# Attention and feed-forward in one program: a new order of the first loads and splits, and no border between the two stages

## The chip, the core and the metric

The kernel runs on one core of a Trainium2 chip. The metric is device time of one execution in microseconds (us). Five engines work side by side, each through its own list of instructions in order, and meet at semaphores: TensorE (PE; PEld is its weight load), VectorE (DVE), ScalarE (ACT), GpSimd (POOL) and SyncE (SP). SP, and at some places ScalarE, also issues DMA transfers: a wait in front of an issue holds everything that stands behind it in that engine's list.

## The reference

Sixteen batches of x (256 channels x 512 positions) go through attention with 16 heads of 16 channels, then through a gated feed-forward net (FFN) with 512 inputs and 2048 hidden channels whose weights are made ternary in groups of 64; x is added at the end.

```
Q, K, V = (einsum('oc,bct->bto', W, x) for W in (Wq, Wk, Wv))      # 16 heads of 16
att = (Q K^T / 4 + b) * m + (1 - m) * -1e30                        # m: mask of the keys
y = softmax(att) V, as [batch, 256, 512]
wq = w + (clip(round(w / s), -1, 1) * s - w), s = mean|w| of 64    # in bf16, both weights
h = silu(y Wgate^T) * (y Wup^T)
out = x + (h / sqrt(mean(h^2) + eps)) Wproj^T
```

## The kernel before

**Precision.** Products run in fp32r. A factor is split into a lead (the value rounded to fp32r) and a rest (value minus lead), and two or three products are added: `xh`, `xl` for x, `w_h`, `w_l` for the transposed weights, `parts` (for batch 0 `first_h`, `first_l`, which lie in the memory of `probs`) for Q and K, `yh`, `yl` for y, `hh`, `hl` for h.

**Attention.** A batch is four groups of four heads; a group is eight units. In a unit TensorE makes two score banks for the row maxima (line 833, operands `qk`), VectorE reduces each (line 637), and two groups later TensorE makes the scores again with the maximum as an extra row of the operand (line 806), ScalarE takes the exponential (line 532), and TensorE multiplies by V (line 843, "values"). The banks are a ring of seven in PSUM, used in a fixed order; a use waits until its bank was read. Between units stand turns from a table (`TURNS`): projection of the next batch's Q, K and V, transposes of maxima and of y.

**How the operand gets together.** `qk` of a batch is filled by DMA: K and Q rows from a scratch tensor in DRAM, `parts_d` (`load_side`, lines 293 and 294), bias rows from `bias_d` (`load_bias`, line 299), maxima (`load_max`, line 323) and constant rows (line 272). The first maximum of a group waits for `qkx_in` of that group, the first score for `max_in`. Halves 0 and 2 of batch 0 (first half of Q and of K, stored by `store_first`, line 284) feed groups 0 and 1; halves 1 and 3 feed groups 2 and 3.

**Start.** SP issues x, then Wq, Wk, Wv, masks, constant rows, the next batch's x, the first FFN weights to be made ternary, and then the loads of batch 0. TensorE waits for all three weights (one semaphore counting to 48) and transposes them (line 714); ScalarE makes `w_h` (line 495), VectorE `w_l` (line 586) with the bias rows between; GpSimd splits x (lines 420, 422). Then TensorE projects Q and K (line 723) and V (line 732).

**FFN.** Pairs of batches, 16 hidden tiles each: gate and up (line 1166, 16 matmuls), ScalarE's Silu (line 1024), VectorE's `h` and `hl`, ScalarE's `hh`, and one tile later the product with the output weights (line 1152, 8 matmuls, "out matmuls"). In the first pair the weights are also cast into place, by VectorE, GpSimd and ScalarE.

**The border.** Each stage is a `Block` of its own. After the last values TensorE transposes the last batch's y (line 742), VectorE normalises it (lines 646, 648: the four "y tiles"), SP stores it, and all engines meet before any starts the FFN.

## Time and profile before

| | us |
|---|---|
| median of 3 runs (1609.28 to 1614.15) | 1611.53 |
| the profiled execution | 1609.68 |
| its span, first to last instruction | 1607.8 |
| mean granted TensorE clock, share of full | 0.989 |

The span falls into the start (to about 60 us), the steady batches of attention (to 875), a tail of attention in which no maxima are left (to 897) and the FFN (to the end). In the tables of instructions a row gives the start, how long the merged instructions took from the first's start to the last's end, their number, and in brackets how long the engine had stood idle and what ended that. "issue" there is time for which the profile shows no releaser, for example while ScalarE issues DMAs. The granted clock is a share of 2.4 GHz: 0.50 is the level of 1.2 GHz. Matmul ends are modelled.

### The profile page before, as it was taken

To read this page: it belongs to the slowest core of one execution; us is meant where nothing else is said; L and a number is where in the kernel's file an instruction comes from. 1 tells how busy PE (TensorE), PEld (TensorE's weight loads), DVE (VectorE), ACT (ScalarE), POOL (GpSimd) and SP (SyncE) were. 2 spreads that over 40 slices of the span, in tenths; PEclk is the share of its full clock that TensorE was granted. 3 is DMA by queue.
4 is the path that set the end of the run, shared out by engine and by line. 5 is a ranking of instruction groups with operands and counts; after the bars stand their busy time and mean duration, and the time that the engine had idled before them with its cause. 6 is when DMAs were issued, how large, how long until landed. Compare 5 with 4: busy or idle time off the path is not lost. (4 is left out here: it accounts for less than half of the span.)

```text
span 1607.8 us, 24697 instructions
## 1 busy us (share of the span) xinstructions
PE 1562.0 (97%) x8332; PEld 971.4 (60%) x8332; DVE 1002.2 (62%) x1709; ACT 947.0 (59%) x1858; POOL 672.4 (42%) x696
## 2 busy tenths in 40 slices
PE   5899999999999999999999899999999999999998
PEld 4444444444444444444443688888888888888886
DVE  5888898899888988898899522323232322222242
ACT  2587778777877787778788543333333433333332
POOL 2544654465446544554435332424232332323222
PEclk8799999999999999999999999999999999999999
DMA  6555544564456445645475200201010010201010
GB/s 187 154 152 156 164 134 138 156 175 131 139 149 176 135 139 148 179 127 145 126 183 126 77 27 27 79 1 54 26 52 26 27 51 0 78 0 52 0 53 27
DMA packets 126872, 159.79 MB, mean 99 GB/s; under 512 B 39312, under 2 KB 64656, under 8 KB 126768
## 3 DMA queue, kind: packets, MB, share of 16 engines
q1 hardware_dynamic: 126224, 157.44, 34.9%
q8 instruction: 54, 0.88, 0.2%
q10 hardware_dynamic: 544, 1.05, 0.2%
q14 instruction: 50, 0.41, 0.1%
HBM read 94.14 MB, written 56.69 MB: 94 GB/s over the span
## 5 line engine op out<-in xcount | busy, mean ns | idle before, releaser
L637 DVE TENSOR_REDUCE neg_max<-ring 128x1 f32<-128x512 f32 x1024 | 648.1, 684 | 88.1 <-PE ring L833 88.0
L532 ACT ACTIVATE probs<-ring 128x512 f32<-128x512 f32 x1024 | 558.0, 597 | 160.6 <-PE ring L806 155.7
L982 POOL TENSOR_TENSOR ssq<-ssq,sq 128x512 f32<-128x512 f32 x119 | 166.6, 1400 | 443.2 <-ACT sq L1032 443.2
L1080 DVE TENSOR_TENSOR h<-up_ps,silu 128x512 f32<-128x512 f32 x128 | 88.6, 692 | 404.1 <-PE up_ps L1166 326.0
L843 PE MATMUL av_ps<-probs,vx 128*32 128x512 f32 x2048 | 274.5, 608 | 2.3 <-ACT probs L532 2.3
L1030 ACT ACTIVATE hh<-h 128x512 fp32r<-128x512 f32 x128 | 81.0, 633 | 249.5 <-DVE h L1080 249.5
L833 PE MATMUL ring<-qk_even 50*128 50x512 f32 x512 | 198.2, 475 | 13.2 <-DMA qk_even<-parts_d 10.6
L833 PE MATMUL ring<-qk_odd 50*128 50x512 f32 x512 | 199.2, 457 | 3.7 <-DVE neg_max L637 0.9
L1166 PE MATMUL gate_ps<-yh,wgu 128*128 128x512 f32 x512 | 199.3, 389 | 2.3 <-PEq L111 2.3
L1166 PE MATMUL gate_ps<-yl,wgu 128*128 128x512 f32 x512 | 199.2, 389 | 0.0
L1166 PE MATMUL up_ps<-yh,wgu 128*128 128x512 f32 x512 | 199.2, 389 | 0.0
L1166 PE MATMUL up_ps<-yl,wgu 128*128 128x512 f32 x512 | 199.2, 389 | 0.0
L1152 PE MATMUL out_ps<-wp,hh 128*128 128x512 f32 x508 | 198.4, 391 | 0.0
L1152 PE MATMUL out_ps<-wp,hl 128*128 128x512 f32 x508 | 197.7, 389 | 0.0
L806 PE MATMUL ring<-qk_even 52*128 52x512 f32 x512 | 186.0, 456 | 7.0 <-DMA qk_even<-max_p 5.0
L1024 ACT ACTIVATE silu<-gate_ps 128x512 f32<-128x512 f32 x128 | 76.7, 599 | 190.9 <-PE gate_ps L1166 190.9
L806 PE MATMUL ring<-qk_odd 52*128 52x512 f32 x512 | 181.2, 450 | 3.2 <-DVE neg_max L637 1.4
L833 PEld LDWEIGHTS ring<-qk_even 50*128 50x128 f32 x512 | 85.1, 192 | 142.6 <-ACT probs L532 97.9
L833 PEld LDWEIGHTS ring<-qk_odd 50*128 50x128 f32 x512 | 85.0, 184 | 136.3 <-ACT probs L532 104.1
L1084 DVE TENSOR_TENSOR hl<-h,hh 128x512 fp32r<-128x512 f32 x128 | 88.7, 693 | 88.0 <-ACT hh L1030 88.0
L432 POOL CAST parts<-qk_f 128x512 fp32r<-128x512 f32 x60 | 36.6, 610 | 226.8 <-DVE qk_f L611 131.3
L1166 PEld LDWEIGHTS gate_ps<-yh,wgu 128*128 128x128 f32 x512 | 96.1, 188 | 22.5 <-issue 2.5
(104 smaller groups left out, 2220.2 us busy)
## 6 DMA issues: line engine op xcount, KB each, us to landing
parts_d<-parts SPq DMA_DIRECT2D x116, 256.0 KB
qk_even<-parts_d SPq DMA_DIRECT2D x128, 128.0 KB
qk_odd<-parts_d SPq DMA_DIRECT2D x128, 128.0 KB
xs<-in_x_dram SPq DMA_DIRECT2D x16, 512.0 KB, 3.8
wf<-in_L_ffn_w_gate_up_dram SPq DMA_DIRECT2D x32, 256.0 KB, 2.8
qk_even<-parts_d SPq DMA_DIRECT2D x128, 64.0 KB
qk_odd<-parts_d SPq DMA_DIRECT2D x128, 64.0 KB
y_d<-y_s SPq DMA_DIRECT2D x16, 512.0 KB, 3.9
```

Source lines behind the costliest of these rows:

```text
L532: act.activation(probs[:, k, 2 * half + odd, :], bank[:, :], ACT.Exp).then_inc(exp_done, 1)
L637: dve.tensor_reduce(out=neg_max[:, par, c:c + 1], in_=bank[:, :], axis=AX.X, op=ALU.max, negate=True).then_inc(max_done, 1)
L806: pe.matmul(ring[BANK[batch, ("sc", unit, odd)]][:, :], qk[gpar][rows, 1, pair, P * k:P * k + P], qk[gpar][rows, 0, pair, :], start=True, ...
L833: pe.matmul(ring[BANK[batch, what]][:, :], qk[par][rows, 0, pair, P * q:P * q + P], qk[par][rows, 1, pair, :], start=True, stop=True).then ...
L843: last = pe.matmul(av_ps[32 * h:32 * h + 32, :], vx[:, par, k, GH * g + h, :], probs[:, k, h, :], start=(k == 0), stop=(k == TT - 1), tile ...
L982: pool.tensor_tensor(ssq[:, par, :], ssq[:, par, :], sq[:, f % 2, :], ALU.add).then_inc(ssq_done, 1)
L1024: act.activation(silu[:, f % 2, :], gate_ps[f % 2][:, :], ACT.Silu).then_inc(silu_done, 1)
L1030: act.activation(hh[:, f % 2, :], h[:, f % 2, :], ACT.Copy).then_inc(hh_done, 1)
L1080: dve.tensor_tensor(h[:, f % 2, :], up_ps[f % 2][:, :], silu[:, f % 2, :], ALU.mult).then_inc(h_done, 1)
L1084: dve.tensor_tensor(hl[:, f % 2, :], h[:, f % 2, :], hh[:, f % 2, :], ALU.subtract).then_inc(hl_done, 1)
L1152: last = pe.matmul(out_ps[i][:, :], part[:, f % 2, P * i:P * i + P], wp[:, f, :], start=(f == 0 and part is hh), stop=(f == FT - 1 and par ...
L1166: last = pe.matmul(bank[f % 2][:, :], wgu[:, f, side, k, :], part[par][:, k, :], start=(k == 0 and part is yh), stop=(k == KT - 1 and part ...
```

## The change

Two parts. At the start: SP loads Wq, then x, then Wk and Wv, with a semaphore for each weight; the first x is split by ScalarE (`xh`) and VectorE (`xl`); `w_l` of Wk goes ahead of the bias rows and `w_l` of Wv behind the first copy of K; GpSimd fills `vx` with its constants and takes the rests of the first Q; each half has a semaphore of its own; ScalarE issues the bias rows of group 0 and the first maxima; SP loads group 1 ahead of the stores of halves 1 and 3, and the bias rows of groups 1 to 3 behind them. At the border: one `Block` holds both stages, the PSUM banks are shared, and the last transposes and y tiles stand inside the FFN's first tile, with waits where the FFN writes over memory of attention. Most of the diff is indentation and is left out.

```diff
-            sp.dma_start(xs[:, :, :], x[0].rearrange("(k p) t -> p k t", p=P)).then_inc(x_in, 16)
             for i, w in enumerate((wq, wk, wv)):
-                sp.dma_start(w_nat[:, i, :, :], w.rearrange("(k p) c -> p k c", p=P)).then_inc(weights_in, 16)
+            sp.dma_start(w_nat[:, i, :, :], w.rearrange("(k p) c -> p k c", p=P)).then_inc(weights_in[i], 16)
+            if i == 0:
+                sp.dma_start(xs[:, :, :], x[0].rearrange("(k p) t -> p k t", p=P)).then_inc(x_in, 16)
...
-            store_first(0, 1)
-            store_first(2, 2)
-            sp.wait_ge(bias_stored, 16)
-            load_bias(0, 0, 0)
+        store_first(0)
+        store_first(2)
             sp.wait_ge(first_out[0], 32)
             load_side(0, 0, 0)
             sp.wait_ge(first_out[2], 32)
             load_side(0, 1, 0)
-            store_first(1, 3)
-            store_first(3, 4)
-            load_bias(0, 0, 1)
             load_side(0, 0, 1)
             load_side(0, 1, 1)
-            load_bias(0, 0, 2)
-            load_bias(0, 0, 3)
+        store_first(1)
+        store_first(3)
+        for g in (1, 2, 3):
+            load_bias(sp, 0, 0, g)
...
-                if first:
-                    load_max(0, 0, 0)
...
-            split_x(0)
+        pool.memset(vx[:, :, :, :, DH:2 * DH], 0.0).then_inc(v_fill, 1)
+        pool.wait_ge(v_fill, 1)
+        pool.memset(vx[:, :, :, :, DH:DH + 1], 1.0).then_inc(v_fill, 1)
+        for i in range(2):
+            pool.wait_ge(first_lead, 2 * i + 1)
+            pool.wait_ge(first_copied, i + 1)
+            pool.tensor_tensor(first_l[i], first_f[i], first_h[i], ALU.subtract).then_inc(first_split[i], 1)
...
+        act.wait_ge(x_in, 16)
+        for k in range(CT):
+            act.activation(xh[:, k, :], xs[:, k, :], ACT.Copy).then_inc(x_lead, 1)
...
+            if i == 2:
+                act.wait_ge(bias_stored, 16)
+                load_bias(act, 0, 0, 0)
...
+                if batch == 0 and unit - 2 in turns and turns[unit - 2] == ("max", 0):
+                    load_max(act, 0, 0, 0)
...
+        for k in range(CT):
+            dve.wait_ge(x_lead, k + 1)
+            dve.tensor_tensor(xl[:, k, :], xs[:, k, :], xh[:, k, :], ALU.subtract).then_inc(x_split, 1)
             rest_of_w(0)
+        rest_of_w(1)
             dve.wait_ge(const_in, 32)
...
+            if i == 2:
+                rest_of_w(2)
+            dve.wait_ge(first_lead, n + 1)
+            dve.tensor_tensor(first_l[i], first_f[i], first_h[i], ALU.subtract).then_inc(first_split[i], 1)
-            dve.memset(vx[:, :, :, :, DH:2 * DH], 0.0).then_inc(v_fill, 1)
-            dve.wait_ge(v_fill, 1)
-            dve.memset(vx[:, :, :, :, DH:DH + 1], 1.0).then_inc(v_fill, 1)
...
-            for i in range(TT):
-                y_tile(NB - 1, i, ring[i])
...
-            pe.wait_ge(weights_in, 48)
             for i in range(3):
+            pe.wait_ge(weights_in[i], 16)
...
                     if t == EARLY:
+                        last_y.probs_free(pool)
...
+            if f == 10:
+                last_y.sums_free(act)
...
+                if first and f == 0:
+                    for i in range(TT):
+                        last_y.tile(dve, i)
...
+                if f == 0:
+                    last_y.done(pe)
                 wait(pe, hl_done, t + 1)
...
+                if first and f == 0:
+                    last_y.turns(pe)
```

`last_y` holds the waits and the work of the last y: `probs_free` waits for the last values, `sums_free` and `done` for the transposes and the y tiles, `turns` makes the 16 transposes, `tile` one y tile.

The order on SP, from the store of the bias rows to the second side of group 0, before (SP's own load of bias rows stands between):

```order
L327 DMA bias_d<-bias_p 16x1024 [waits bias_step]
L284 DMA parts_d<-probs 8x16x512 [waits first_split]
L284 DMA parts_d<-probs 8x16x512
L284 DMA parts_d<-probs 8x16x512 [waits first_split]
L284 DMA parts_d<-probs 8x16x512
L299 DMA qk_even<-bias_d 2x2x512 [waits bias_stored]
L299 DMA qk_even<-bias_d 2x2x512
L293 DMA qk_even<-parts_d 32x2x512 [waits first_out0]
```

and now, from the second side of group 0 to the stores of halves 1 and 3 (`parts_d<-probs`):

```order
L305 DMA qk_even<-parts_d 32x2x512 [waits first_out2]
L306 DMA qk_even<-parts_d 16x2x512
L305 DMA qk_even<-parts_d 32x2x512
L306 DMA qk_even<-parts_d 16x2x512
L305 DMA qk_even<-parts_d 32x2x512
L306 DMA qk_even<-parts_d 16x2x512
L305 DMA qk_even<-parts_d 32x2x512
L306 DMA qk_even<-parts_d 16x2x512
L305 DMA qk_even<-parts_d 32x2x512
L306 DMA qk_even<-parts_d 16x2x512
L305 DMA qk_even<-parts_d 32x2x512
L306 DMA qk_even<-parts_d 16x2x512
```

The two bias loads are gone from SP's list there, the wait on `first_out0` follows the stores at once, and the eight loads of group 1 stand directly behind the four of group 0's second side; the stores of halves 1 and 3 come after them.

ScalarE's list around the first copy of maxima (`max_f`), before:

```order
L246 DMA parts_d<-parts 8x16x512
L525 ACTIVATE max_f<-ring 16x128 [waits max_turned]
L544 ACTIVATE wmag<-wf 128x512 [waits wf_in]
L544 ACTIVATE wb<-wf 128x512 [waits wf_in]
L544 ACTIVATE wsign<-wf 128x512 [waits wf_in]
```

and now:

```order
L246 DMA parts_d<-parts 8x16x512
L529 ACTIVATE max_f<-bank 16x128 [waits max_turned]
L548 ACTIVATE wmag<-wf 128x512 [waits wf_in]
L260 DMA qk_even<-max_p 1x8x128 [waits max_split]
L260 DMA qk_even<-max_p 1x8x128 x3
L548 ACTIVATE wb<-wf 128x512 [waits wf_in]
L548 ACTIVATE wsign<-wf 128x512 [waits wf_in]
```

The four loads of the maxima moved from SP, where they stood behind all loads of batch 0, to ScalarE, one cast behind the copy.

TensorE's list at the border, before (the branches are the end of one block and the start of the next):

```order
L843 MATMUL av_ps<-probs,vx 32x512 x3
L742 MATMUL ring<-ident,av_s 128x128 [waits av_copied,max_copied]
L742 MATMUL ring<-ident,av_s 128x128 x15
L111 UNCONDITIONAL_BRANCH
L1130 UNCONDITIONAL_BRANCH [waits barrier_Pool_Activation_PE_DVE_SP_release]
L1166 MATMUL gate_ps<-yh_54,wgu 128x512 [waits gate_cast,y_split]
```

and now, from the end of tile 0's up product:

```order
L1189 MATMUL bank<-yl_56,wgu 128x512
L867 MATMUL bank<-ident,av_s 128x128 [waits av_copied,max_copied]
L867 MATMUL bank<-ident,av_s 128x128 x15
L1189 MATMUL bank<-yh_54,wgu 128x512 [waits gate_cast]
L1189 MATMUL bank<-yl_56,wgu 128x512
```

The transposes moved behind the 16 matmuls of the first FFN tile, and the wait of all engines is gone; the first out matmul waits for `y_done` in its place.

## Rows read from the trace of the kernel before

**Rows 1.** the page, part 1: busy us (share of the span) xinstructions
```profile
PE 1562.0 (97%) x8332; PEld 971.4 (60%) x8332; DVE 1002.2 (62%) x1709; ACT 947.0 (59%) x1858; POOL 672.4 (42%) x696
```

**Rows 2.** timeline of SP's queue, start: start us, us, engine, line, operation
```profile
13.77 0.34 SPq L327 DMA_DIRECT2D bias_d<-bias_p  x1
...
15.27 3.34 SPq L284 DMA_DIRECT2D parts_d<-probs  x4
...
18.65 2.77 SPq L299 DMA_DIRECT2D qk_even<-bias_d  x2
...
24.11 0.30 SPq L293 DMA_DIRECT2D qk_even<-parts_d  x1
...
47.87 2.78 SPq L323 DMA_DIRECT2D qk_even<-max_p  x4
```

**Rows 3.** timeline of PE, first batch
```profile
7.17 2.79 PE L714 MATMUL ring<-ident,probs 128*128 128x128 f32 x12 [7.17 <-DMA probs<-in_L_cond_Wv_dram]
...
9.67 0.79 PE L723 MATMUL ring<-xh,w_h 128*128 128x512 f32 x1
...
28.39 2.34 PE L833 MATMUL ring<-qk_even 50*128 50x512 f32 x8 [8.89 <-DMA qk_even<-parts_d]
...
48.80 0.50 PE L833 MATMUL ring<-qk_even 50*128 50x512 f32 x1 [0.17 <-DMA qk_even<-parts_d]
...
53.90 0.79 PE L806 MATMUL ring<-qk_even 52*128 52x512 f32 x2 [4.59 <-DMA qk_even<-max_p]
...
67.06 0.39 PE L732 MATMUL ring<-w_h,xh 128*128 128x256 f32 x1
...
80.47 0.39 PE L833 MATMUL ring<-qk_odd 50*128 50x512 f32 x1
```

**Rows 4.** timelines of POOL and ACT, start
```profile
4.65 0.61 POOL L420 CAST xh<-xs 128x512 fp32r<-128x512 f32 x1 [3.16 <-DMA xs<-in_x_dram]
...
5.35 1.26 POOL L422 TENSOR_TENSOR xl<-xs,xh 128x512 fp32r<-128x512 f32 x1
...
12.29 0.60 ACT L513 ACTIVATE probs<-ring 128x512 fp32r<-128x512 f32 x1 [1.69 <-PE ring L723]
...
41.60 0.27 ACT L525 ACTIVATE max_f<-ring 16x128 f32<-16x128 f32 x1 [4.23 <-issue]
```

**Rows 5.** timeline of DVE, first batch
```profile
29.19 4.88 DVE L637 TENSOR_REDUCE neg_max<-ring 128x1 f32<-128x512 f32 x8 [7.96 <-PE ring L833]
...
55.16 0.69 DVE L637 TENSOR_REDUCE neg_max<-ring 128x1 f32<-128x512 f32 x1 [2.64 <-PE ring L833]
...
57.03 0.77 DVE L666 TENSOR_TENSOR wbig<-wmag,wlimit 128x512 bf16<-128x512 bf16 x1
```

**Rows 6.** windows of one us: us, busy of five engines, PEclk, DMA share, GB/s
```profile
53.00:54.00 1.00, 0.10 (x2) 0.10 (x2) 0.00 (x0) 0.00 (x0) 0.92 (x2) 0.50 0.87 283
...
66.00:67.00 1.00, 1.00 (x8) 0.30 (x4) 0.23 (x2) 0.04 (x1) 0.77 (x1) 0.84 0.47 139
...
892.00:893.00 1.00, 0.33 (x4) 0.00 (x0) 0.00 (x0) 0.60 (x1) 0.00 (x0) 1.00 0.00 0
```

**Rows 7.** timeline of PE, end of attention and first FFN tile
```profile
891.26 1.07 PE L843 MATMUL av_ps<-probs,vx 128*32 128x512 f32 x8 [0.70 <-ACT probs L532]
...
893.14 1.94 PE L742 MATMUL ring<-ident,av_s 128*128 128x128 f32 x16 [0.81 <-ACT av_s L537]
...
897.41 0.47 PE L1166 MATMUL gate_ps<-yh,wgu 128*128 128x512 f32 x1 [2.33 <-PEq L111]
...
904.74 0.39 PE L1152 MATMUL out_ps<-wp,hh 128*128 128x512 f32 x1
```

**Rows 8.** timelines of ACT and DVE, same stretch
```profile
897.94 1.28 ACT L1024 ACT_TABLE_LOAD   x1
...
893.80 0.26 DVE L646 RECIPROCAL rsum<-ring 128x16 f32<-128x16 f32 x1 [4.15 <-PE ring L742]
...
895.96 0.42 DVE L648 TENSOR_TENSOR y_s<-ring,rsum 128x256 f32<-128x256 f32 x1
```

More of the change, by code:

```diff
@@ L1217, in adaln_ffn, with _ @@
             y_in=sem("y_in"), y_lead=sem("y_lead"), y_split=sem("y_split"), y_out=sem("y_out"))
[L1218 to L1219 removed]
+        banks = [ctx.enter_context(nc.psum_tensor(f"bank{i}", [P, T], F32)) for i in range(RING + 1)]
+        heads, last_y = attention(nc, ctx, at, shared, banks, x, mask, wq, wk, wv, b, w_gate_up, w_proj,
+                                  parts_d, bias_d, y_d, wgu_d, wp_d)
+        mlp = feed_forward(nc, ctx, at, shared, banks, last_y, x, y_d, out)
+        block = ctx.enter_context(nc.Block())
+        @block.sync
+        def _(sp):
+            heads.sync(sp)
+            mlp.sync(sp)
+        @block.gpsimd
+        def _(pool):
+            heads.gpsimd(pool)
+            mlp.gpsimd(pool)
+        @block.scalar
+        def _(act):
+            heads.scalar(act)
+            mlp.scalar(act)
+        @block.vector
+        def _(dve):
+            heads.vector(dve)
+            mlp.vector(dve)
+        @block.tensor
+        def _(pe):
+            heads.tensor(pe)
+            mlp.tensor(pe)
 _INS = ["x", "cond_2048", "L0_cond_Wq", "L0_cond_Wk", "L0_cond_Wv", "L0_cond_b", "L0_ffn_w_gate_up", "L0_ffn_w_proj"]
```

1823 lines of the change are left out of this document (910 added, 913 removed).

## The prediction

> **What bounds the kernel now.** I read the page's busy shares first: TensorE is busy 1562.0 of 1607.8 us [rows 1], so nearly all of the run is TensorE's own work, and a change that takes none of that work away can only win back some of the 45.8 us in which TensorE stands, or time in which its clock is down. The timelines then show where it stands: twice in the first batch and once where attention ends. (a) After the first projections TensorE waits 8.89 us, to 28.39, for the first rows of `qk_even` [rows 3]. SP's queue shows what lies before that: the first store of parts is issued at 15.27, SP spends 18.65 to 21.42 on two loads of bias rows, and the K rows go out at 24.11 [rows 2]. (b) TensorE waits 4.59 us, to 53.90, for the first maxima; SP issues their load only at 47.87 [rows 2, 3], although ScalarE copied these maxima out at 41.60 [rows 4]. VectorE stands 2.64 us of that, to 55.16 [rows 5]. After this wait the granted clock is 0.50, the 1.2 GHz level, and it comes back in the microsecond from 66 [rows 6]. (c) From the last product of probabilities and V (891.26, eight matmuls in 1.07 us) to the first FFN matmul (897.41) TensorE does 16 transposes and then waits 2.33 us for the other engines [rows 7].
>
> **The change, part by part.**
>
> *Weights ahead of x, one semaphore each.* Before, all 12 transposes wait for Wv and take 9.67 - 7.17 = 2.50 us, 0.21 each [rows 3]. Now eight are done when Wv lands, and Wv is still the fourth load, so it lands as before: 7.17 + 4 x 0.21 = 8.0. That is 1.67 us earlier for the first projection, if its other inputs are there. x was in at 4.65 as the first load [rows 4]; the three weights of 256 KB behind it were in by 7.17, 0.84 us each, so behind one of them I put x at 5.5 (bounds: 4.65, and 7.17). ScalarE then needs 0.60 an operation [rows 4] and VectorE about 0.69 (its 128x512 reduce) [rows 5]: two casts of x to 6.7, w_h of Wq to 7.3, behind it w_l at 8.0. That just fits; with x at 7.17 it would be 1.7 late and the gain gone. GpSimd's own split (0.61 + 1.26 an x tile [rows 4]) leaves the path.
>
> *First split of Q on GpSimd, K on VectorE.* GpSimd takes 1.26 us a subtraction [rows 4] where VectorE takes about 0.69, so this costs the Q store 0.6. Q's projection takes as long as before, 12.29 - 9.67 = 2.62 to ScalarE's first use of it [rows 3, 4], and ends at 10.6, two ScalarE copies end at 11.8, the subtraction at 13.1: SP can store 2.2 us earlier than 15.27. The memset of `vx` on GpSimd is not in the trace there; even at four times its 1.26 it ends at 7, and it is wanted after 18. No cost.
>
> *Bias rows on ScalarE's queue.* SP no longer stands in 18.65 to 21.42. I give this no gain of its own, since SP waited again before 24.11 for its store to land [rows 2]. ScalarE now stands until the bias store has landed. Before, that was by 18.65, issued at 13.77 [rows 2]; the bias steps move up with the third w_l behind them, to about 11.4, so landing is 16.3. Behind it on ScalarE stand the rest of Q and K and four copies of V, eight operations of at most 0.6 = 4.8; with 2.77 for the two issues they are done at 23.9, ahead of the first maximum. No cost.
>
> Of the 2.2 us the transfers decide how much arrives. The weight and x loads ahead in the queue move up by no more than 0.7 (SP's own issuing holds them), so the bounds are 0.7 and 2.2; I take the middle, 1.4: first maximum at 27.0.
>
> *First maxima on ScalarE's queue.* ScalarE copies them at 41.60 - 1.4 = 40.2; GpSimd's two operations are at most 0.61 + 1.26, so 42.4; four issues take 2.78 as on SP or 4.23 as ScalarE's own stores did [rows 2, 4]: 45.2 to 46.6; before, TensorE went on 53.90 - 50.65 = 3.25 us after the last issue. So they land at 48.4 to 49.9, where TensorE asks for them at about 47.9 (48.80 + 0.5 - 1.4). What matters is VectorE: it had reduces until 55.16 - 2.64 = 52.52, now until 51.1, so it no longer runs dry, and its next reduce starts at 51.1 instead of 55.16: 4.1 us (1.4 + 2.64).
>
> What is late next is VectorE itself. From there to the end of unit 23 are 15 reduces at 4.88 / 8 = 0.61 [rows 5], two compares at 0.77 less overlap (0.65) and a short limit: 10.5 us, to 61.6. TensorE's V projection follows its last maximum, two reduces before that: 60.3. Before it stood at 67.06, because from 53.90 TensorE ran at 1.2 GHz. From 67.06 to 80.47, the first maximum of batch 1, it ran at 2.4 GHz on the same work [rows 3], so batch 1 starts at 73.7: **6.8 us** earlier. The later batches go on at TensorE's pace and keep that.
>
> One rule speaks against this part. The row is the load of maxima: issued by SP at 47.87, waited for until 53.90, 6.0 us from first issue to use [rows 2, 3]. The Trainium skill, "DMA: Bandwidth & Descriptors", section "Issuing engines are not separate DMA queues", says that transfers from several engines run on the same 16 DMA engines and interleave, so that another issuer saves only issuing time. By that alone the transfer is no shorter; it still starts earlier, and 42.4 + 6.0 = 48.4, so the sum stays unless the backlog holds it (second rival).
>
> *No border.* TensorE goes from the last product (end 892.26, as eight take 1.0) into gate and up of tile 0: 16 matmuls at 0.227 (32 in 904.74 - 897.41 = 7.33 with a first start of 0.08) = 3.63, to 895.9; the 16 transposes, 1.94 [rows 7], to 897.8; gate and up of tile 1 to 901.4; then the first out matmul, before at 904.74. That is **3.3 us**. Others must keep up. ScalarE copied its last values by 893.1 (TensorE's transposes waited for that); cast 0.6, table load 1.28 [rows 8], so Silu from 895.0 to 895.6; VectorE's h waits for up, 895.9, to 896.6; hh 897.3, hl 898.0; the four y tiles take 896.38 - 893.80 = 2.58 [rows 8]: 900.6, and the out matmul wants them at 901.4. So 0.8 us of margin. Bounds: 1.5, if table load and casts follow each other later by 2.6, and 3.5, with the branch and first fetch counted. That the weight transfers have landed by then is read from the DMA share, 0.00 from 892 to 893 [rows 6]; the second y store now lands behind the FFN's start and is wanted only by a cast seven tiles later.
>
> **Sum.** 6.8 + 3.3 = 10.1. The profiled execution took 1609.68 us (span 1607.8 and 1.9 around it): 1599.6. It lies 1.9 below the median of the runs shown, 1611.53, so against that median 1601.4; I say 1601.5.
>
> **Rivals.**
> 1. *The clock stays at 1.2 GHz through units 16 to 23.* For: it dropped after each wait of the first batch. Against: the wait that preceded it should be short now. Then TensorE needs 67.06 - 53.90 = 13.2 us from about 49, to 62.2: 4.9 instead of 6.8, total 8.2: 1603.3. Chance 0.20.
> 2. *The maxima land no earlier in effect.* ScalarE's load stands behind its own four stores of 256 KB, and the DMA engines are busy with groups 2 and 3. For: DMA share is 0.87 still at 53 [rows 6], and even the group before it came 0.17 late at 48.80 [rows 3]. If it lands after 52.5, of the first stage only the 1.4 stays: 4.7 with the border, 1606.8. Chance 0.13.
> 3. *The border gives half*: y tiles or Silu late, 1.5 instead of 3.3: 1603.2. Chance 0.06.
> 4. *Slower.* The stores of the second halves of Q and K are now queued behind the eight loads of group 1, 8 x 0.30 us or more of SP's issuing [rows 2], and groups 2 and 3 wait for these stores to land. Place: the maximum at 48.80 [rows 3]. Each microsecond after 51 stops VectorE, and it eats up the rest from 51 + 4.1 + 3.3 on, so a landing after 58.4, some ten us later than before, makes the kernel slower; at 64 it is 1617. I see 3 to 4 us of shift at most, partly given back by the earlier start. Chance 0.05.
>
> The forecast keeps 0.56, with 1598.5 to 1604 as its own range (first stage 5.5 to 8, border 2.5 to 3.5, and 1 us for the run). The range for 8 in 10, 1597.5 to 1607.5, takes in rivals 1 to 3. A measurement here tells about 0.3%, 4.8 us, from no change: below 1606.7 is faster. That holds for the forecast, rivals 1 and 3 and some of rival 2: 0.85; within 0.3%: the rest of rival 2, 0.11; slower 0.04.
>
> **What would show it.** First projection at 8.0, first maximum at 27.0, no wait of VectorE near 52, the clock at 1.00 from 54 to 66, batch 1's first maximum at 73.7, no TensorE gap after the last product, first out matmul 10.1 us before 904.74. Wrong if the wait for maxima on `qk_even` stays over 3 us, if a wait for groups 1 or 2 takes its place, or if the first out matmul waits for y.

## The result, and the profile after

The changed kernel takes 1606.42 us (median of 20 runs, 1603.47 to 1613.44), the kernel before 1613.13 (20 runs beside them). The ratio is 0.9964, interval [0.9953, 0.9975]: 0.36% faster, 5.8 us, where the prediction had 10.1. The two profiled executions differ by 4.3 us in span (1607.8 and 1603.5), and that pair is read first.

Where the 4.3 us come from is seen on TensorE's timeline of the kernel after, first batch; these lines answer to [rows 3], with the last transposes of the weights and two later waits added:

```profile
6.46 1.97 PE L711 MATMUL bank<-ident,probs 128*128 128x128 f32 x8 [1.72 <-DMA probs<-in_L_cond_Wk_dram]
8.23 0.79 PE L720 MATMUL bank<-xh,w_h 128*128 128x512 f32 x1
...
28.59 2.34 PE L830 MATMUL bank<-qk_even 50*128 50x512 f32 x8 [10.69 <-DMA qk_even<-parts_d]
...
38.81 0.73 PE L830 MATMUL bank<-qk_even 50*128 50x512 f32 x4 [1.82 <-DMA qk_even<-bias_d]
...
52.17 0.50 PE L803 MATMUL bank<-qk_even 52*128 52x512 f32 x1 [1.30 <-DVE qk_f L618]
...
78.17 0.40 PE L830 MATMUL bank<-qk_odd 50*128 50x512 f32 x1
...
79.30 0.50 PE L803 MATMUL bank<-qk_even 52*128 52x512 f32 x2 [0.72 <-DMA qk_even<-max_p]
...
93.49 0.50 PE L803 MATMUL bank<-qk_even 52*128 52x512 f32 x2 [1.04 <-DMA qk_even<-max_p]
```

The projections start at 8.23 instead of 9.67, but the first maximum stands at 28.59, no earlier than 28.39: the wait only grew, from 8.89 to 10.69. The wait of 4.59 for the first maxima is gone. Batch 1 then starts 2.30 us earlier (78.17 against 80.47), not 6.8, and loses most of that again in two waits for maxima that the trace of the kernel before does not have, 0.72 and 1.04.

SP's queue in the same stretch answers to [rows 2]:

```profile
13.52 2.69 SPq L296 DMA_DIRECT2D parts_d<-probs  x4
...
21.74 0.34 SPq L305 DMA_DIRECT2D qk_even<-parts_d  x1
...
24.32 0.30 SPq L305 DMA_DIRECT2D qk_even<-parts_d  x1
...
55.60 4.63 SPq L260 DMA_DIRECT2D qk_even<-max_p  x4
...
75.37 2.75 SPq L260 DMA_DIRECT2D qk_even<-max_p  x4
...
89.60 2.66 SPq L260 DMA_DIRECT2D qk_even<-max_p  x4
```

SP issues the first stores 1.75 us earlier (13.52 against 15.27), and yet the K rows go out at 24.32, later than 24.11. Further on it issues the second, the third and the fourth maxima of batch 0 at 55.60, 75.37 and 89.60. In the kernel before these stand at 58.13, 75.55 and 89.77:

```profile
58.13 2.70 SPq L323 DMA_DIRECT2D qk_even<-max_p  x4
...
75.55 2.75 SPq L323 DMA_DIRECT2D qk_even<-max_p  x4
...
89.77 2.66 SPq L323 DMA_DIRECT2D qk_even<-max_p  x4
```

So in this pair SP's queue gained 0.2 us there, whatever the start gained. It no longer issues the first maxima (2.78 us), but the stores of halves 1 and 3, now behind the loads of group 1, go out at 29.82 instead of 25.87, and the rows of group 2 that wait for them at 38.49 instead of 36.77. It comes to the second maxima 2.53 us earlier, but these four issues take 4.63 us instead of 2.70. The granted clock after the first maxima, windows of the kernel after ([rows 6]; the clock is the third number from the right):

```profile
53.00:54.00 1.00, 0.83 (x5) 0.32 (x4) 1.00 (x3) 1.00 (x4) 1.00 (x1) 1.00 1.06 401
54.00:55.00 1.00, 0.62 (x5) 0.19 (x2) 1.00 (x3) 1.00 (x3) 0.92 (x3) 0.93 0.65 229
...
56.00:58.00 2.00, 2.00 (x9) 0.72 (x10) 2.00 (x4) 1.39 (x3) 1.84 (x3) 0.50 0.50 161
...
64.00:66.00 2.00, 2.00 (x14) 1.56 (x11) 1.29 (x2) 1.09 (x2) 1.84 (x3) 0.73 0.29 76
```

It falls to the 1.2 GHz level at 55 and is back only by 65, behind TensorE's short waits for VectorE (1.30 before 52.17, and more up to 55).

At the border the trace is as forecast. TensorE, then VectorE, of the kernel after, answering to [rows 7, 8]:

```profile
890.22 1.07 PE L840 MATMUL bank<-probs,vx 128*32 128x512 f32 x8 [0.72 <-ACT probs L536]
891.22 0.50 PE L1189 MATMUL bank<-yh,wgu 128*128 128x512 f32 x1
...
894.99 1.91 PE L867 MATMUL bank<-ident,av_s 128*128 128x128 f32 x16
...
900.38 0.39 PE L1175 MATMUL bank<-wp,hh 128*128 128x512 f32 x1
```
```profile
899.42 0.42 DVE L877 TENSOR_TENSOR y_s<-bank,rsum 128x256 f32<-128x256 f32 x1
```

The last product is 1.04 earlier than in the kernel before, the first out matmul 4.36 earlier. So 3.32 us are the border's (3.3 forecast), 1.04 the start's (6.8 forecast). The last y tile ends at 899.84, 0.54 before it is wanted.

### The profile page after: what moved, and what is told of

Its sections match the earlier page's. It is cut to its first block, busy times and chain, and to the rows that moved or that the text cites. A ratio compares the mean times of both kernels' runs of the same rounds, so it can differ in the third digit from the quotient of the medians.

```text
span 1603.5 us, 24687 instructions
## 1 busy us (share of the span) xinstructions
PE 1561.6 (97%) x8332; PEld 970.2 (61%) x8332; DVE 1000.3 (62%) x1707; ACT 950.1 (59%) x1860; POOL 674.2 (42%) x696
## 4 chain that ended last, share of the span: by engine, by line
PE 81%; DVE 12%; SPq 3%; issue 1%; DMA 1%; ACT 1%; POOL 0%; DVEq 0%; POOLq 0%
PE bank L1189 29%; PE bank L1175 14%; PE bank L840 12%; PE bank L830 11%; DVE neg_max L637 8%; PE bank L720 6%; PE bank L803 4%; PE bank L729 3%; PE bank L739 1%; DVE wscale L658 1%; SPq L305 1%; DVE wabs L653 1%; DVE qk_f L618 1%; SPq L260 1%; SPq L306 1%
## 5 line engine op out<-in xcount | busy, mean ns | idle before, releaser
L637 DVE TENSOR_REDUCE neg_max<-bank 128x1 f32<-128x512 f32 x1024 | 648.1, 684 | 85.4 <-PE bank L830 85.3
L536 ACT ACTIVATE probs<-bank 128x512 f32<-128x512 f32 x1024 | 559.5, 598 | 155.7 <-PE bank L803 150.6
L1189 PE MATMUL bank<-yh,wgu 128*128 128x512 f32 x1024 | 398.6, 389 | 0.0
L1189 PE MATMUL bank<-yl,wgu 128*128 128x512 f32 x1024 | 398.4, 389 | 0.0
L840 PE MATMUL bank<-probs,vx 128*32 128x512 f32 x2048 | 274.5, 608 | 2.3 <-ACT probs L536 2.3
L1189 PEld LDWEIGHTS bank<-yh,wgu 128*128 128x128 f32 x1024 | 192.2, 188 | 40.8 <-issue 0.8
L830 PE MATMUL bank<-qk_even 50*128 50x512 f32 x512 | 198.1, 471 | 15.9 <-DMA qk_even<-parts_d 10.7
L830 PE MATMUL bank<-qk_odd 50*128 50x512 f32 x512 | 199.1, 456 | 3.5 <-DVE neg_max L637 0.9
L1175 PE MATMUL bank<-wp,hh 128*128 128x512 f32 x508 | 198.4, 391 | 0.0
L1175 PE MATMUL bank<-wp,hl 128*128 128x512 f32 x508 | 197.7, 389 | 0.0
L1102 DVE TENSOR_TENSOR hl<-h,hh 128x512 fp32r<-128x512 f32 x128 | 88.6, 692 | 88.3 <-ACT hh L1047 88.3
```

The source lines that it names most:

```text
L536: act.activation(probs[:, k, 2 * half + odd, :], bank[:, :], ACT.Exp).then_inc(exp_done, 1)
L637: dve.tensor_reduce(out=neg_max[:, par, c:c + 1], in_=bank[:, :], axis=AX.X, op=ALU.max, negate=True).then_inc(max_done, 1)
L830: pe.matmul(ring[BANK[batch, what]][:, :], qk[par][rows, 0, pair, P * q:P * q + P], qk[par][rows, 1, pair, :], start=True, stop=True).then ...
L840: last = pe.matmul(av_ps[32 * h:32 * h + 32, :], vx[:, par, k, GH * g + h, :], probs[:, k, h, :], start=(k == 0), stop=(k == TT - 1), tile ...
L1102: dve.tensor_tensor(hl[:, f % 2, :], h[:, f % 2, :], hh[:, f % 2, :], ALU.subtract).then_inc(hl_done, 1)
L1175: last = pe.matmul(out_ps[i][:, :], part[:, f % 2, P * i:P * i + P], wp[:, f, :], start=(f == 0 and part is hh), stop=(f == FT - 1 and par ...
```

## The experiments

For the start, a marker is used that later batches do not blur: the time at which GpSimd casts the first maxima of batch 2. It is 150.91 before and 150.20 after. Two executions of the same start can lie 0.9 apart there: the second run below, with the start of before, has 150.62, and the first, with the start of after, 149.29. So a difference of less than one us between two markers tells nothing by itself.

### Start and border apart

The border put back behind the new start, and the start of before with one block:

```diff
+        for stage in (heads, mlp):
+            with nc.Block() as block:
+                block.sync(stage.sync)
...
```

> The new start with the border of the kernel before put back (two blocks, the last transposes and y tiles ahead of the border). Theory: the start is worth about 1.0 us, as the last product of attention moved from 891.26 to 890.22, so the first out matmul comes near 903.7 and the ratio to the kernel before is near 0.9994. Rival: the start is worth the rest of the measured gain, 5.8 - 3.3 = 2.5 us or more, and the trace of after was an unlucky execution of it: last product at 888.8 or earlier, ratio 0.9984 or below. If the border is worth more than the trace shows, the ratio is 1.000 or above.

> The start of the kernel before with the stages joined in one block. Theory: the last product of attention stays near 891.3, the first out matmul comes 3.3 us earlier than 904.74, near 901.4, ratio near 0.9979. Rival: start and border are not independent (the late y store and weight casts collide with something), then the first out matmul moves by less than 2 or more than 4.5 us.

Measured: the start alone 0.9995 [0.9982, 1.0009], marker 149.29; the border alone 0.9977 [0.9964, 0.9991], first out matmul 3.6 us earlier than before:

```profile
901.13 0.39 PE L1171 MATMUL bank<-wp,hh 128*128 128x512 f32 x1
```

The border is worth what the trace said: 3.32 of these 3.6 us lie between the last product (890.97) and the first out matmul. The start by itself cannot be told from nothing: its interval ends at 0.18%, 2.9 us, far below 6.8. The start alone was 1.6 ahead of before at the marker; its last product came at 894.82, since that execution lost 1.22 us to a late load of maxima at 200 and 1.51 to another at 884.83 and had the clock at half in its last batch.

Both traces show the two waits for maxima at the start of batch 1. TensorE of the start alone, then of the border alone:

```profile
78.02 0.50 PE L805 MATMUL bank<-qk_even 52*128 52x512 f32 x2 [1.16 <-DMA qk_even<-max_p]
```
```profile
79.80 0.49 PE L799 MATMUL bank<-qk_even 52*128 52x512 f32 x2 [1.00 <-DMA qk_even<-max_p]
```

So the start of before meets the wait as well, in an execution that begins batch 1 at 78.40 and not at 80.47. The start alone began batch 1 at 76.47, 4.00 us ahead of before, and SP issued its third maxima at 74.09, 1.46 ahead; 1.59 us were left at the first maxima of batch 1 on GpSimd.

### What holds the first maximum

Move the loads ahead of the first stores. First x of batch 1, mask row and FFN weights all behind; then the mask row and weights alone:

```diff
-        load_x(1, 1)
-        load_w(0)
...
         store_first(2)
+        sp.dma_start(xs[:, :, :], x[1]...).then_inc(x_in, 16)
...
         load_side(0, 1, 0)
+        sp.dma_start(mask_b[:, 1, :], ...).then_inc(mask_in[1], 16)
+        load_w(0)
```

> The kernel after with the load of x of batch 1 (512 KB) issued behind the stores of the first halves of Q and K, and the mask row (256 KB) and the first FFN weights (768 KB) behind the first rows of group 0. Theory: the first stores waited behind these 1.5 MB, so the bias store lands near 14.5 instead of 19.2, the first store near 18 instead of 21.7, and the first maximum starts near 25 instead of 28.6. Rival 1: the stores' own transfer sets the landing (1 MB in stores at about 200 GB/s is 5.2 us from 13.5 on, and x then stands before the rows): first maximum at 27 to 28.6. Rival 2: what is gained there is lost at the next wait (bias rows of group 1, projections of batch 1 waiting for x, ScalarE's cast waiting for the weights): first maximum early, but the first maximum of batch 1 still near 78 and the time unchanged.

> The kernel after with x of batch 1 loaded where it was, and only the mask row (256 KB) and the FFN weights (768 KB) of the next steps issued behind the rows of group 1 (two of ScalarE's casts of these weights in batch 0 moved from units 3 and 4 to 8 and 9). Theory: the first stores are then alone in the transfers, the bias store lands near 14.5, SP issues the first rows of Q near 19.5 and of K near 22, nothing is issued behind them that shares their transfer, and the first maximum starts near 26 instead of 28.6; VectorE runs on without a gap from there, so its reduces up to unit 15 move by the same 2.6 if groups 1 and 2 keep up. Rival: the rows of groups 1 and 2 are late instead (1 MB now stands in front of the stores of the second halves), and what was gained is lost by 50.

In the first, the rows of Q went out at 19.97 but the first maximum came at 30.90, later than in the kernel after and than either rival had it: 5.4 us from the last issue to the first maximum instead of 2.56. The mask row and the weights were issued right behind the rows of K (25.49 to 27.33), and the second run, which moves them further back, does not have this delay; that they held up the rows ahead of them is likely, not shown. The marker is 153.67. SP and TensorE of the second:

```profile
13.71 3.44 SPq L295 DMA_DIRECT2D parts_d<-probs  x4
...
19.45 0.34 SPq L304 DMA_DIRECT2D qk_even<-parts_d  x1
...
22.72 0.30 SPq L304 DMA_DIRECT2D qk_even<-parts_d  x1
```
```profile
27.00 2.34 PE L832 MATMUL bank<-qk_even 50*128 50x512 f32 x8 [9.07 <-DMA qk_even<-parts_d]
...
40.14 0.73 PE L832 MATMUL bank<-qk_even 50*128 50x512 f32 x4 [4.16 <-DMA qk_even<-bias_d]
```

With stores issued at the same time as in the kernel after, their rows follow 2.3 and 1.6 us earlier, and the first maximum is 1.6 earlier (2.6 was expected). But the trace of after is a late one. In eleven traced executions that share its start up to there (after, and ten of the edits of this document) the stores are issued between 13.38 and 15.39, the rows of K go out between 22.73 and 24.41, and the first maximum comes between 27.29 and 28.76, 28.05 in the middle; two of them have the rows of K at 22.73 and 22.74 with the 1 MB still ahead. So what that 1 MB costs is between nothing and 1.6 us, and one execution can't say more. The issue of the stores is not what holds them: issued at 13.38 they were followed by rows at 24.14, issued at 14.51 by rows at 23.39. What is left is the stores' own time. In the kernel after DMA moves about 200 GB/s at a share of 0.51 to 0.54 from 17 to 21, where little but these four stores is under way; 1 MB at that rate is 5.2 us:

```profile
17.00:18.00 1.00, 0.90 (x8) 0.70 (x6) 0.00 (x0) 0.00 (x0) 0.00 (x0) 1.00 0.52 201
...
20.00:21.00 1.00, 0.00 (x0) 0.00 (x0) 0.00 (x0) 0.99 (x3) 0.00 (x0) 0.86 0.53 205
```

The Trainium skill, "DMA: Bandwidth & Descriptors", section "Why a DMA increments its semaphore by 16 and not by 1", says that a copy is spread over the largest number of engines, up to 16, that divides the slowest dimension of both sides. These stores write 8 heads of 16 rows, so that is 8 of 16, and the share of half agrees. No run here shows such a store in another shape.

What there was of a gain did not last: the bias rows of group 1 were 4.16 late (1.82 after), and the marker is 151.56. That is the rival of this run. The ratios, 0.9974 [0.9959, 0.9989] and 0.9955 [0.9939, 0.9971], cannot be told from the 0.9964 of the kernel after.

### Bias rows on SP

```diff
+        sp.wait_ge(bias_stored, 16)
+        for g in (0, 1):
+            load_bias(sp, 0, 0, g)
         sp.wait_ge(first_out[0], 32)
...
```

> The kernel after with the bias rows of groups 0 and 1 issued by SP while it waits for its first store, instead of by ScalarE (group 0) and behind the stores of the second halves (group 1). Theory: ScalarE's 6.30 us of standing before 20.00 go, the halves 1 and 3 are ready near 16, and TensorE's 1.82 us of waiting for the bias rows of group 1 before 38.81 go too; the first maximum stays near 28.6, since SP still waits for its first stores; the third maxima still hold the scores of batch 1 to 79.3, so nothing of it is left at the end. Rival: the bias rows stand in front of the first rows of Q in the transfers and the first maximum comes 1 to 2 us later.

The first maximum came at 28.48 and the wait for the bias rows of group 1 was gone, but TensorE waited 1.38 for VectorE at 39.84 in its place, and 1.28 at 52.44 as in the kernel after; marker 149.49, ratio 0.9967 [0.9951, 0.9984]. So most of the 1.82 was hidden behind VectorE, which had work queued.

### The first maxima back on SP

```diff
+            if first:
+                load_max(sp, 0, 0, 0)
...
-                if batch == 0 and unit - 2 in turns and turns[unit - 2] == ("max", 0):
-                    load_max(act, 0, 0, 0)
```

> The kernel after with the load of the first maxima on SP again, behind the rows of groups 2 and 3. Theory: TensorE waits 2 to 4 us for these maxima near 53 and VectorE runs dry as before, the first maximum of batch 1 comes at 79 to 80.5 instead of 78.17, but since SP's queue holds the scores of batch 1 to 79.3 and 93.5 anyway, the last product moves by 0.7 at most, to 890.2 to 890.9: the part to which 4.1 us were given is worth under 0.7. Rival: the wait goes through to the end, last product at 892 or later.

```profile
53.25 0.79 PE L803 MATMUL bank<-qk_even 52*128 52x512 f32 x2 [4.32 <-DMA qk_even<-max_p]
...
80.61 0.50 PE L803 MATMUL bank<-qk_even 52*128 52x512 f32 x2 [1.48 <-DMA qk_even<-max_p]
...
94.74 0.49 PE L803 MATMUL bank<-qk_even 52*128 52x512 f32 x2 [0.96 <-DMA qk_even<-max_p]
```

The wait of 4.32 is back, and batch 1 starts at 78.73, only 0.56 later than after. At the marker it is 151.42, 1.2 behind after and 2.1 behind the start alone: more than the 0.7 expected, far from 4.1. The last product, 892.53, is literally the rival's, but a wait of 1.02 for a load of maxima in batch 5 (308.42), which has nothing to do with the edit, is in it. Ratio 0.9972 [0.9958, 0.9986].

### The clock, and what stands behind it

Ten matmuls that nothing reads, where TensorE waits in units 16 to 18 of batch 0:

```diff
+                for _ in range({16: 5, 17: 2, 18: 3}.get(unit, 0) if first else 0):
+                    pe.matmul(av_ps[:, :], w_h[:, 0, 0, 0:P], w_h[:, 0, :, :], start=True, stop=True, skip_group_check=True)
```

> The kernel after with ten added matmuls that nothing reads (into the bank that the products use only later), five in unit 16, two in unit 17, three in unit 18 of batch 0, where TensorE stands for about 2.2 us. Theory: the half clock from 55 to 65 follows from TensorE's standing there and costs VectorE the 4.2 us in which it waits between 58 and 67; with the clock kept at 1.00, the V projection starts near 61.5 instead of 64.45 and the first maximum of batch 1 near 75 instead of 78.17, but the scores then wait for the third maxima, whose load SP issues at 75.37: under 1 us is left at the end. Rival 1: the clock falls all the same, and the added matmuls cost up to 2 us. Rival 2: the clock stays up and VectorE still waits: then something else than the clock set the pace.

Here TensorE had waited 1.85 us before 51.21 for rows of group 2; the clock fell at 52, came back at 55 and was 1.00 from 56 to 66, where it is 0.50 in the kernel after. Batch 1 started at 77.40, and the scores waited 1.95 us for the third maxima, to 79.74, against 79.30 in the kernel after. Marker 150.57, ratio 0.9978 [0.9964, 0.9991]. The gain from the clock ended at the third maxima, as expected. So SP's load of these was moved up:

```diff
                 load_qkx(batch + 1, 1 - par, 0)
+                if first:
+                    load_max(sp, 2, par, 2)
                 load_qkx(batch + 1, 1 - par, 1)
...
```

> The kernel after with the load of the third maxima of batch 0 issued between the two groups of rows that SP loads for batch 1, instead of behind both. Theory: both kernels come to the end of that stretch of SP's queue at 75.4 to 75.8, whatever the start gained, and the first scores of batch 1 cannot start before about 79.3; with the load issued at 69.9 its landing is near 76, the wait of 0.72 before 79.30 is gone and the end of attention moves by 0.7 us or so, more in an execution where the clock held up before it. Rival: the rows of group 1 of batch 1, now 2.8 us later, are late in their turn (a wait of TensorE on them near unit 8 of batch 1), and the end does not move.

Alone it took away the wait at 79.30 and left 0.38 of the one at 93.49. The marker, 149.37, is no earlier than that of the start alone, the last product (890.76) no earlier than in the kernel after, and the ratio 0.9974 [0.9959, 0.9989]. With the ten matmuls:

> The same with the ten added matmuls of the run before in units 16 to 18, which brought the clock back by 56. Theory: now the gain from the clock is not given back at the third maxima: clock 1.00 from 56 to 66, first maximum of batch 1 near 77, first scores right behind it, end of attention 2 to 2.5 us ahead of the kernel after (last product near 888), ratio to the kernel before near 0.995. Rival: another wait takes the place (the second maxima, rows of group 2 near 51, values of batch 1), and the last product stays within 0.7 of 890.2.

TensorE and two windows of that run:

```profile
73.70 0.39 PE L835 MATMUL bank<-qk_odd 50*128 50x512 f32 x1
...
91.46 0.79 PE L806 MATMUL bank<-qk_even 52*128 52x512 f32 x2 [3.18 <-DMA qk_even<-max_p]
```
```profile
92.00:96.00 4.00, 4.00 (x18) 0.85 (x15) 1.39 (x3) 1.75 (x4) 0.00 (x0) 0.50 0.73 258
96.00:100.00 4.00, 4.00 (x19) 1.49 (x19) 2.10 (x4) 2.94 (x7) 0.72 (x2) 0.50 0.48 178
```

The clock stayed at 1.00 from 50 to 66, and batch 1 began at 73.70: the 73.7 of the prediction. Then all of it was lost in one place. SP issued the fourth maxima at 87.63, TensorE waited 3.18 us for them, and ran at the lower clock up to about 101. The marker is 151.74, behind both kernels. The median, 1609.43 (0.997 [0.9956, 0.9984]), is no better than after's.

### Relieving SP

The next nine runs take this wall away in several ways. The shift rows of batch 1 (3.34 us of issuing at 60.27) early, and combinations with the third and fourth maxima early:

```diff
         store_first(2)
+        load_shift(1)
         sp.wait_ge(first_out[0], 32)
...
```

> The kernel after with the four shift rows of batch 1 (3.34 us of SP's issuing at 60.27) issued by SP at the start, in the 5.5 us in which it waits for its first store. Theory: SP's queue is what gives back the start's gain: it reaches the third maxima of batch 0 at 75.4 and the fourth at 89.6 in both kernels, and TensorE waits for these at 79.30 (0.72) and 93.49 (1.04). With 3.3 us of issuing out of that stretch both are issued 2 to 3.3 us earlier, both waits go, and the last product comes 1.5 to 1.8 us before 890.22. Rival: SP is held there by the landing of its stores or by `scored`, not by its own issuing; then the third maxima stay near 75 and nothing moves.

```profile
16.47 5.56 SPq L284 DMA_DIRECT2D qk_odd<-shift_row  x4
...
71.11 2.65 SPq L260 DMA_DIRECT2D qk_even<-max_p  x4
```

The third maxima went out at 71.11 instead of 75.37, and no wait of 0.4 us or more for maxima is left in the trace. The marker is 148.22 and the last product 888.33, 1.9 us earlier than after, as expected, though the four issues took 5.56 us in the new place and the first maximum came at 30.45. In this execution SP's queue is thus what had given the start's gain back. The median of the runs, 1609.03 (0.9972 [0.9958, 0.9985]), does not show it; the traced execution is the fastest of the twelve.

> The shift rows early as in the run before, the bias rows of groups 0 and 1 on SP at the start, the third maxima of batch 0 between the first two groups of rows of batch 1, its fourth maxima between the last two, and the ten added matmuls in units 16 to 18. Theory: the clock holds from 56 to 66, the first maximum of batch 1 comes near 74 as in the run with the added matmuls and the third maxima early, and the wait of 3.18 for the fourth maxima that took it all back there (to 91.46, with the clock at half behind it from 92 to 102) is gone: last product near 886, 4 to 5 us ahead of after, ratio to before near 0.9937. Rival: a next wall stands right behind (rows of groups 2 and 3 of batch 1, now behind the fourth maxima, or x of batch 2), and the last product stays within 1 of 890.2.

> The same without the ten added matmuls. Theory: the clock is at half from about 54 to 65 as in after, so the first maximum of batch 1 comes near 78, but what the start gained (2.3 at 78.17) is now kept to the end: last product near 888.5, 2 us behind the run with the added matmuls and 1.7 ahead of after. If the clock does not matter, the two runs end together.

> As the combined run with the added matmuls, with the third and fourth maxima issued between the groups of rows in every batch and not only the first. Theory: in single executions a wait of 1.1 to 1.5 us for the fourth maxima stands in a later batch (200.09 in one, 468.22 and 735.38 in another), once with the clock at half behind it; issued ahead of the last group, the y store and the weight stores they land 2 us earlier and such waits go. Median up to 2 us below the combined run, and the spread of its runs smaller. Rival: these waits are not from the order on SP but from a slow transfer; then the median and the spread stay.

In all three the bias rows on SP stood behind the shift rows, and the first maximum came at 31.6 to 32.2, 3.0 to 3.6 us late. With the matmuls the marker is 149.11, without them 151.79: the clock decides 2.7 us in this pair of executions. The last products, 896.09 and 894.60, miss both forecasts, with the clock at half in the last batch of both and 2.34 us of waiting for maxima at 884.62 in the first. Ratios 0.9968 [0.9953, 0.9983] and 0.999 [0.9974, 1.0005], whose intervals overlap. With the order changed in every batch the marker was 147.89, but the median rose to 1613.15 (1.0002 [0.9987, 1.0018]), and the trace shows a place that costs 4 us. The fourth maxima now stood in front of the y store and the weight stores also at the end, so that SP reached its 7.19 us transpose of the last batch at 838.08 instead of 834.63, and the maxima behind it were 4.06 late:

```profile
838.08 7.19 SPq L322 DMA_TRANSPOSE p_n<-wp_d  x1
845.32 2.90 SPq L260 DMA_DIRECT2D qk_odd<-max_p  x4
```
```profile
849.62 0.80 PE L803 MATMUL bank<-qk_odd 52*128 52x512 f32 x2 [4.06 <-DMA qk_odd<-max_p]
```

The shift rows on ScalarE's queue, alone, with the matmuls, and with the maxima early as well:

```diff
         copy_v(0, 0, 1, ring[5])
+        act.wait_ge(fills, 1)
+        act.wait_ge(max_scored, 1)
+        for side, row in enumerate((ROW_BIAS, ROW_MAX)):
+            for odd in range(2):
+                act.dma_start(qk[1][HALF * odd + row:HALF * odd + row + 2, side, :, :]...).then_inc(shift_in[1], 16)
...
```

> The kernel after with the four shift rows of batch 1 issued by ScalarE behind the first maximum, where it stands for 10.6 us, instead of by SP at 60.27. Theory: the first maximum stays near 28.6, the third maxima are issued near 72 instead of 75.37 and the fourth near 86, the waits at 79.30 and 93.49 go, and the last product comes near 888.3, 1.8 ahead of after. Rival: rows of group 1 or 2 are held up by the shift rows in the transfers, and the gain is lost before 55.

> The same with the ten added matmuls in units 16 to 18. Theory: the clock holds at 1.00 from 56 to 66, which moves the first maximum of batch 1 from 78 to 74 to 77; the third and fourth maxima, issued near 72 and 86, then hold the scores again, at about 76 and 90, so about half of it is left: last product 886 to 888. If the clock were all, it would be 884 to 885.

> The same with the third and the fourth maxima of batch 0 ahead of the second group of rows that stands with them. Theory: first maximum of batch 1 near 74 to 76 and no wait for maxima after it: last product 884.5 to 886, 4 to 5.5 us ahead of after, which with the 1.0 that after had is near the 6.8 forecast; median near 1602. Rival: rows of batch 1 behind the maxima are late, last product 888 or later.

All three failed at the same place. ScalarE, SP and TensorE of the first:

```profile
28.15 6.93 ACTq L527 DMA_DIRECT2D qk_odd<-shift_row  x4
...
38.29 6.34 ACTq L246 DMA_DIRECT2D parts_d<-parts  x4
```
```profile
28.23 6.69 SPq L296 DMA_DIRECT2D parts_d<-probs  x4
34.96 10.37 SPq L252 DMA_DIRECT2D qk_even<-bias_d  x6
```
```profile
44.98 1.22 PE L834 MATMUL bank<-qk_even 50*128 50x512 f32 x4 [7.96 <-DMA qk_even<-bias_d]
```

While both queues issued, SP's ten issues took 17.06 us; in the kernel after they took 3.32 and 3.13. TensorE waited 7.96 us for the bias rows (6.65 and 11.93 in the other two). Markers 153.16, 150.03, 155.56; ratios 1.0009 [0.9994, 1.0023], 0.9988 [0.9975, 1.0], 0.9982 [0.9973, 0.9992]. The rival came true. Only part of it is the issuing: SP was done with the two bias rows of group 1 at 37.7 instead of 35.1, and TensorE had them 6.2 us later, so 3.6 us lie behind the issue. Why both became slow is open. The DMA share, 0.41 to 0.50 from 30 to 38 and 0.29 from 38 to 40, looks low, but it is a mean over 16 engines: in the kernel after it is 0.12 from 60 to 64, where SP issues only the shift rows, about two engines of 16, so a few engines can be full at such a share.

Last, the order of the maxima alone, in batch 0 only, with the ten matmuls, and the same with the shift rows in SP's wait at 36:

```diff
                 load_qkx(batch + 1, 1 - par, 2)
+                if first:
+                    load_max(sp, 3, par, 3)
                 load_qkx(batch + 1, 1 - par, 3)
...
```

> The kernel after with the third and fourth maxima of batch 0 issued ahead of the second group of rows that stands with them, and the ten added matmuls in units 16 to 18; shift and bias rows as in after. Theory: first maximum of batch 1 near 74 as in the run without the fourth maxima early; SP has these issued by 84.5 instead of 90.3, so the wait at 91.46 and the half clock behind it go, and the last product comes near 886 (4 us ahead of after, 5 ahead of before). Rival: the next load in SP's queue (second rows of batch 1, or the stores of the second halves) becomes the wait, last product at 888.5 or later.

> The same with the shift rows of batch 1 issued by SP ahead of its wait for the second stores (36.3 to 38.5 in after). Theory: 3.3 us of issuing in a wait of 2.2 us makes the rows of group 2 about 1 us later, which TensorE pays at 50 as 0.5 to 1.5 us, and the third and fourth maxima come 3 us earlier than they are needed: no better than the run without it, last product 886 to 887.5. If it ends before 885.5, SP's stretch was still the bound there.

SP and TensorE of the first of the two:

```profile
70.71 2.75 SPq L260 DMA_DIRECT2D qk_even<-max_p  x4
...
83.61 2.66 SPq L260 DMA_DIRECT2D qk_even<-max_p  x4
```
```profile
50.59 0.50 PE L837 MATMUL bank<-qk_even 50*128 50x512 f32 x1 [1.83 <-DMA qk_even<-parts_d]
...
76.75 0.39 PE L837 MATMUL bank<-qk_odd 50*128 50x512 f32 x1
```

It takes 1603.11 us (1601.76 to 1606.11, 6 runs), 0.9929 [0.9913, 0.9946] of the kernel before: faster than both kernels, since its interval lies below that of the kernel after. The marker is 147.82, 2.4 ahead of after and 3.1 ahead of before, and no wait for maxima of batch 0 is left. From the run with the third maxima early and the same matmuls (0.997 [0.9956, 0.9984]) it differs only in the place of the fourth maxima, and the two intervals do not overlap: that place is worth about 0.4%, or 6 us, with the matmuls in. What the order is worth without them no run shows. In the traced execution rows of group 2 were 1.83 late, so that batch 1 began at 76.75 and not at 73.70. The last product came at 891.04 there, within the rival's bounds: a wait of 0.81 at 357.72 and a stretch at the lower clock in the last batch lie between, and this execution is the slowest of the six:

```profile
868.00:870.00 2.00, 2.00 (x9) 1.15 (x7) 1.47 (x3) 1.44 (x3) 1.47 (x2) 0.50 1.56 146
```

In the kernel after the same stretch stands at 1.00. So the last product is no fair measure of the start from one execution. The second of the two lost 4.99 us to the rows of group 2 (56.60), more than the 0.5 to 1.5 expected: four shift issues took 4.88 there. Marker 153.71, ratio 0.9981 [0.9965, 0.9997].

## Why the prediction was off

*First projection, 8.0.* 8.23, near, but by luck, as the reason was another. The prediction had eight transposes done when Wv landed and four left. The trace has four done when Wk landed, at 6.46, after a wait of 1.72; the other eight followed in one go, 1.97 us, and none waited for Wv.

*First maximum, 27.0.* Failed: 28.59, so the 1.4 were -0.2 in this pair. Over the eleven executions with this start, 28.05 in the middle, against 28.39 and 28.90 with the start of before, they were 0.3 to 0.9. The step said that the transfers ahead "move up by no more than 0.7" and took the middle between 0.7 and 2.2. An earlier issue of the stores mostly waited longer. A bound at 0 was missing: the stores' landing was never read against the 1.5 MB in front of them and their own 5 us, though [rows 2] shows SP's K rows going out 5.5 us after the store's last issue. How the delay divides between the two is open.

*Bias rows on ScalarE's queue, no cost.* Their store landed at 19.2 instead of 16.3 and ScalarE stood 6.3 us for it, but with these rows on SP the first maximum is where it was (28.48).

*First maxima on ScalarE's queue, 4.1.* VectorE did not run dry at 52 and the wait of 4.59 went, as the step said. That its saving goes on to the end did not hold: putting the load back on SP costs 1.2 to 2.1 at the marker.

*The clock at 1.00 from 54 to 66.* Failed; the condition of rival 1 came true, and batch 1 began 2.30 us earlier instead of rival 1's 4.9. The prediction took TensorE's wait for the maxima as the one that drops the clock; when it went, waits of 1.30 and less for VectorE did the same. With the matmuls added the clock stayed up in one execution and batch 1 began at 73.70, so the working of the 6.8 can come true. In the two others with the same start and the added matmuls, rows of group 2 came 1.85 and 1.83 late, and batch 1 began at 77.40 and 76.75.

*"The later batches go on at TensorE's pace and keep that."* Failed, and no rival held it. In the pair, 4.5 of the 6.8 us were missing when batch 1 began, and of the 2.30 that were there only 0.70 is left by the first maxima of batch 1 (97.71 to 97.01 on GpSimd). This step alone would have undone the forecast. SP's list sets when the third and fourth maxima go out: 75.4 and 89.6 in the kernel after, 75.6 and 89.8 in the kernel before, 74.1 to 75.9 and 88.3 to 90.1 in the start alone, the border alone and the run with the matmuls alone. TensorE can't run ahead of them. Where batch 1 began 6.77 us earlier than before the loss was total; with the fourth maxima moved up as well 3.1 us stayed, and the time fell from 0.997 to 0.9929 of the kernel before.

*The border, 3.3.* 3.32, with y tiles 0.54 ahead instead of 0.8; alone it measured 0.9977. Rival 3 did not happen. Rival 4 has its mechanism but not its price: the stores of halves 1 and 3 go out 3.95 us later, and in five of the six traced executions that share the start of after up to there TensorE waits 1.25 to 1.89 us for the rows of group 2 near 50; the sixth, without this wait, is the trace of after itself. The prediction had named that wait as a sign of being wrong.

The time fell into the wide range, 1597.5 to 1607.5, but not into the forecast's own, 1598.5 to 1604. That the wide range holds it is luck: it was drawn for rivals 1 to 3, and what ended the start's gain is none of them. The mechanism was right for the border and wrong for the start, which was worth 1.04 us in the trace instead of 6.8.

## What to carry to other kernels

A gain at the start lasts only up to the next point where an engine that did not gain hands something over: follow each queue's list to the end of the stretch, and ask at which time it reaches the next thing that the bound engine waits for. Where that time did not move, the gain ends there, and a short wait can cost more than itself when the clock falls behind it. Before giving an earlier issue to a transfer, sum what is in front of it in the transfers, and its own time.

## What the runs showed of the hardware

Issuing from a second engine did not come free. Ten issues of SP took 17.06 us while ScalarE issued eight in 6.93 and 6.34 (15.8 and 15.6 in the two other such runs), and 6.45 us in the kernel after, where ScalarE's own issues began at 36.49, behind them. The Trainium skill, "DMA: Bandwidth & Descriptors", section "Issuing engines are not separate DMA queues", has concurrent issuing save the sequencer's time; here it doubled that time and more, and the measurement decides. What the two queues share, the runs do not show.

With ten matmuls without use, 2.8 us in all at full clock, put where TensorE waits, the granted clock was 1.00 from 56 to 66 in six of the eight kernels that have them; in the other two, rows came 5 and 12 us late ahead of them. In the kernels before and after, and in all ten of the edits without them, it was 0.50 for 6 us or more between 54 and 68.

In the last batch the clock fell to 0.50 for 3 to 7 us in ten of the twenty traced executions (the one shown above, those of the start alone and of the bias rows on SP among them) and not in the others (before and after among them), behind a wait of 0.72 or 0.73 that stands in all twenty; what makes the difference is not shown. From that wait to the last product it takes 23.1 us before and after, and 25.6 in the execution shown above and with the bias rows on SP: 2.5 us, more than most edits tried here.
